# Graph layer on one core: 256-column weight matmuls joined into 512-column ones, degree quarters copied by ScalarE

## The edit

In blocks 2 to 6 the rounded and the rest parts of the weights lie side by side, so that one matmul of 512 columns multiplies the high part of `h` or of the product by both; the low part is multiplied by the rounded weights in 256 columns as before. Each tile then fills a PSUM bank of its own (banks 4 to 7) with two halves, and VectorE takes both: `take_own` has four operations in place of two, `join_rows` eight in place of four. In blocks 0 to 6 the fold of the degrees is no longer a matmul: ScalarE copies the four quarters of partitions of `part` beside each other (`gather_quarters`), VectorE sums them (`sum_columns`), and ScalarE copies the sums back to the quarters (`spread_columns`). Block 7 keeps the matmul.

```diff
@@ -54,7 +54,6 @@
 
     square_at = [(30, 31), (45, 49)] + [(o - 10, o - 9) for o in own_at[2:]]
     move_at = [32, 50] + [o - 8 for o in own_at[2:]]
-    degrees_at = [w + 1 for w in weigh_at[:-1]]
 
     product_at = [31, 46, 63, 75, 86] + [last_unit[q] + 3 for q in range(5, Q)]
 
@@ -63,6 +62,9 @@
     halves_at = [(38, 39), (57, 58)]
     flip_at = [40, 60, 65, 70, 82, 98, 114]
     runs_at = [41, 61, 69, 78, 89, 100, 115]
+    gather_at = [r + 2 for r in runs_at]
+    columns_at = [r + 3 for r in runs_at]
+    spread_at = [r + 4 for r in runs_at]
 
     norm_at = [0, 0, 1, 2] + [2 * p - 5 for p in range(4, PAIRS)]
 
@@ -90,8 +92,9 @@
         h_row = shared[:, 0, :].rearrange("p (r a f) -> p r a f", r=2, a=2)
         own = shared[:, 1, :].rearrange("p (t f) -> p t f", t=UI)
         total_dma = shared[:, 2:4, :].rearrange("p q (a r) -> p q a r", a=UJ)
-        w_hi = sb("w_hi", [P, KC, 2, F], F32R)
-        w_lo = sb("w_lo", [P, KC, 2, F], F32R)
+        w_parts = sb("w_parts", [P, KC, 2, 2, F], F32R)
+        w_hi = w_parts[:, :, :, 0, :]
+        w_lo = w_parts[:, :, :, 1, :]
         p_hi = sb("p_hi", [P, KC, R], F32R)
         p_lo = sb("p_lo", [P, KC, R], F32R)
 
...
+        quarters = sb("quarters", [32, 4, R // 32])
+        columns = sb("columns", [32, UI, 4])
...
@@ -171,6 +180,7 @@
 
         MAIN = [[0, 1], [2, 3]]
         SMALL = [4, 5]
+        WIDE = range(2, Q - 1)
         SUMMED = 7
 
         TAIL = [4, 5, 0, 1]
@@ -353,6 +363,22 @@
                         act.wait_ge(s_used, last_unit[q] + 1)
                     nc.scalar.activation(p_hi[:, k, :], banks[:, MAIN[q % 2][k], :], ACT.Copy).then_inc(s_phi, 1)
 
+            def gather_quarters(q):
+
+                act.wait_ge(s_part, q + 1)
+                if q >= 1:
+                    act.wait_ge(s_columns, q)
+                for n in range(4):
+                    nc.scalar.activation(quarters[:, n, :], part[32 * n:32 * n + 32, :], ACT.Copy).then_inc(s_gathered, 1)
+
+            def spread_columns(q):
+
+                act.wait_ge(s_columns, q + 1)
+                if q >= 1:
+                    act.wait_ge(s_deg, q)
+                for n in range(4):
+                    nc.scalar.activation(deg[32 * n:32 * n + 32, 2, :], columns[:, :, n], ACT.Copy).then_inc(s_spread, 1)
+
             def relu(q):
                 act.wait_ge(s_joined, q + 1)
                 nc.scalar.activation(own[:, :, :], own[:, :, :], ACT.Relu).then_inc(s_relu, 1)
@@ -380,8 +406,13 @@
                         product_high(q)
                     if s == weigh_at[q] + 8:
                         relu(q)
+                for q in range(Q - 1):
+                    if s == gather_at[q]:
+                        gather_quarters(q)
+                    if s == spread_at[q]:
+                        spread_columns(q)
             act.wait_ge(s_above, 1)
-            act.wait_ge(s_deg, 3 * Q)
+            act.wait_ge(s_deg, Q + 2)
             act.wait_ge(s_owned, Q)
             for t in (0, 1):
                 seeded = nc.scalar.activation(banks[:, TAIL[t], 0:F], own[:, t, :], ACT.Copy, scale=deg[:, 0, t:t + 1])
@@ -480,7 +511,7 @@
             def sum_runs(q):
                 dve.wait_ge(s_flipped, q + 1)
                 if q >= 1:
-                    dve.wait_ge(s_summed, q)
+                    dve.wait_ge(s_gathered, 4 * q)
                 nc.vector.tensor_reduce(part[:, :], total_dma[:, 0, 0, :].rearrange("p (c s) -> p c s", s=32), AX.X, ALU.add) \
                   .then_inc(s_part, 1)
 
@@ -511,17 +542,29 @@
                     nc.vector.tensor_tensor(p_lo[:, k, :], banks[:, MAIN[q % 2][k], :], p_hi[:, k, :].bitcast(F32),
                                             ALU.subtract).then_inc(s_plo, 1)
 
+            def sum_columns(q):
+                dve.wait_ge(s_gathered, 4 * q + 4)
+                if q >= 1:
+                    dve.wait_ge(s_spread, 4 * q)
+                nc.vector.tensor_reduce(columns[:, :, :].rearrange("p t n -> p (t n)"),
+                                        quarters[:, :, :].rearrange("p n c -> p c n"), AX.X, ALU.add).then_inc(s_columns, 1)
+
             def degrees(q):
-                dve.wait_ge(s_summed, q + 1)
-                if q == 0:
-                    dve.wait_ge(s_quarter, 5)
+                dve.wait_ge(s_spread, 4 * q + 4)
+                nc.vector.tensor_scalar(deg[:, 0, :], deg[:, 2, :], DEG_EPS, None, ALU.add).then_inc(s_deg, 1)
+                dve.wait_ge(s_deg, q + 1)
+                nc.vector.reciprocal(deg[:, 1, :], deg[:, 0, :]).then_inc(s_rdeg, 1)
+
+            def last_degrees():
+                dve.wait_ge(s_summed, 1)
+                dve.wait_ge(s_quarter, 5)
                 nc.vector.tensor_tensor(picked[:, :, :], banks[:, SUMMED, 0:R // 32].rearrange("p (t n) -> p t n", n=4),
                                         in_quarter[:, :, :], ALU.mult).then_inc(s_deg, 1)
-                dve.wait_ge(s_deg, 3 * q + 1)
+                dve.wait_ge(s_deg, Q)
                 nc.vector.tensor_reduce(deg[:, 2, :], picked[:, :, :], AX.X, ALU.add).then_inc(s_deg, 1)
-                dve.wait_ge(s_deg, 3 * q + 2)
+                dve.wait_ge(s_deg, Q + 1)
                 nc.vector.tensor_scalar(deg[:, 0, :], deg[:, 2, :], DEG_EPS, None, ALU.add).then_inc(s_deg, 1)
-                dve.wait_ge(s_deg, 3 * q + 3)
+                dve.wait_ge(s_deg, Q + 2)
                 nc.vector.reciprocal(deg[:, 1, :], deg[:, 0, :]).then_inc(s_rdeg, 1)
 
             def take_own(q):
@@ -529,6 +572,17 @@
                     dve.wait_ge(s_bsum, 1)
                 else:
                     dve.wait_ge(s_final, 16 * q)
+                if q in WIDE:
+                    for n in range(2):
+                        dve.wait_ge(s_own, 2 * q + n + 1)
+                        nc.vector.tensor_tensor(own[:, 2 * n:2 * n + 2, :], banks[:, 4 + 2 * n:6 + 2 * n, 0:F],
+                                                b_sum[:, :, :].broadcast_to([P, 2, F]), ALU.add).then_inc(s_main, 1)
+                    for n in range(2):
+                        dve.wait_ge(s_main, 3 * (q - 2) + n + 1)
+                        taken = nc.vector.tensor_tensor(own[:, 2 * n:2 * n + 2, :], banks[:, 4 + 2 * n:6 + 2 * n, F:2 * F],
+                                                        own[:, 2 * n:2 * n + 2, :], ALU.add)
+                    taken.then_inc(s_owned, 1)
+                    return
                 for n in range(2):
                     dve.wait_ge(s_own, 2 * q + n + 1)
                     if q == Q - 1:
@@ -543,6 +597,18 @@
                 dve.wait_ge(s_weighed, 2 * q + 2)
                 dve.wait_ge(s_owned, q + 1)
                 dve.wait_ge(s_rdeg, q + 1)
+                if q in WIDE:
+                    for half in range(2):
+                        if half == 1:
+                            dve.wait_ge(s_main, 3 * (q - 2) + 3)
+                        for t in range(UI):
+                            last = nc.vector.scalar_tensor_tensor(
+                                out=own[:, t, :], in0=banks[:, 4 + t, half * F:half * F + F], scalar=deg[:, 1, t:t + 1],
+                                in1=own[:, t, :], op0=ALU.mult, op1=ALU.add)
+                            if half == 0 and t == UI - 1:
+                                last.then_inc(s_main, 1)
+                    last.then_inc(s_joined, 1)
+                    return
                 for t in range(UI):
                     last = nc.vector.scalar_tensor_tensor(
                         out=own[:, t, :], in0=banks[:, SMALL[t // 2], (t % 2) * F:(t % 2 + 1) * F],
@@ -605,8 +671,10 @@
                         flip_sums(q)
                     if s == runs_at[q]:
                         sum_runs(q)
+                    if s == columns_at[q]:
+                        sum_columns(q)
                 for q in range(Q):
-                    if s == weigh_at[q] + 4:
+                    if s == weigh_at[q] + 4 and q < Q - 1:
                         degrees(q)
                     if s == weigh_at[q] + 5:
                         join_rows(q)
@@ -615,7 +683,7 @@
             sum_runs(Q - 1)
             dve.wait_ge(s_owned, Q)
             nc.vector.tensor_tensor(own[:, :, :], own[:, :, :], x_sb[:, (Q - 1) * UI:, :], ALU.add).then_inc(s_above, 1)
-            degrees(Q - 1)
+            last_degrees()
             dve.wait_ge(s_above, 1)
             for t in (2, 3):
                 seeded = nc.vector.tensor_scalar(banks[:, TAIL[t], 0:F], own[:, t, :], deg[:, 0, t:t + 1], None, ALU.mult)
@@ -699,6 +767,15 @@
                 else:
                     done.then_inc(s_used, 2)
 
+            def multiply_wide(t, hi, lo, w):
+
+                bank = banks[:, 4 + t, :]
+                for k in range(KC):
+                    nc.tensor.matmul(bank, hi(k), w_parts[:, k, w, :, :].rearrange("p l f -> p (l f)"), start=(k == 0), stop=False)
+                for k in range(KC):
```

(37 more changed lines are left out.)

## What the kernel has to compute

```python
h = jnp.maximum(_layernorm(x, axis=-1), 0.0)
deg = jnp.sum(adj, axis=1, keepdims=True) + 1e-05
h_neigh = (adj / deg) @ h
out = h_neigh @ W_neigh.T + b_neigh + h @ W_self.T + b_self
x = x + jax.nn.relu(out)
```

## The kernel as it stood

| what | value |
|---|---|
| median of 3 runs | 409.09 us (408.65 to 409.32) |
| profiled execution, its own time | 408.78 us |
| its span | 407.0 us |
| TensorE matmul busy | 401.8 us, 99%, 1941 matmuls |
| TensorE share of the chain that ended last | 98% |
| VectorE busy | 358.7 us, 88% |
| ScalarE busy | 257.1 us, 63% |
| ScalarE copy of 128x1024 (`adj_hi`, L308), mean | 1060 ns |
| ScalarE copy of 128x512 (`p_hi`, L354), mean | 595 ns |
| VectorE busy from 300 to 320 us | 19.64 us of 20 |
| VectorE's gap ahead of `p_lo` (L511) at 227.39 us | 1.21 us |

### Its profile

One profiled execution on the slowest core, in us unless ns is written; L12 is line 12 of the kernel. 1 busy time (PEld: TensorE's weight loads), 2 busy tenths in 40 slices (PEclk: granted clock), 3 DMA queues, 4 the chain that ended last, 5 costly groups with the idle time before them and its releaser, 6 DMA issues.

```text
span 407.0 us, 5646 instructions
## 1 busy us (share of the span) xinstructions
PE 401.8 (99%) x1941; PEld 337.9 (83%) x1941; DVE 358.7 (88%) x478; ACT 257.1 (63%) x330; POOL 78.1 (19%) x111
## 2 busy tenths in 40 slices
PE   7999999999999999999999999999999999999997
PEld 4888888888888888888888888888888888888886
DVE  5899999999999699598899897699969898669983
ACT  5787666738932469435957775493885585388511
POOL 4567776500000021000010010001000100000000
PEclk9999999999999999999999999999999999999999
DMA  8998999988988579987679779667895798846121
GB/s 311 402 305 328 324 313 294 261 240 206 281 242 244 145 221 212 323 284 209 213 202 305 204 197 297 236 179 176 203 372 210 154 304 238 242 174 204 51 81 52
DMA packets 28652, 96.05 MB, mean 236 GB/s; under 512 B 3152, under 2 KB 4688, under 8 KB 28624
## 3 DMA queue, kind: packets, MB, share of 16 engines
q1 hardware_dynamic: 22720, 75.64, 52.2%
q0 software_dynamic: 5328, 19.40, 25.3%
q10 hardware_dynamic: 576, 0.66, 0.5%
HBM read 87.82 MB, written 4.19 MB: 226 GB/s over the span
## 4 chain that ended last, share of the span: by engine, by line
PE 98%; DMA 1%; DVE 1%; ACT 0%; issue 0%; DVEq 0%; POOL 0%; POOLq 0%
PE banks L662 79%; PE banks L714 6%; PE banks L736 5%; PE banks L679 2%; PE banks L678 2%; PE banks L680 2%; PE banks L639 1%; DMA x_sb<-x_in 1%; PE banks L694 0%; PE banks L695 0%; PE banks L696 0%; DVE x_sb L628 0%; PE banks L750 0%; PE banks L726 0%; PE banks L754 0%; ACT shared L311 0%
## 5 line engine op out<-in xcount | busy, mean ns | idle before, releaser
L430 DVE TENSOR_TENSOR adj_lo<-adj_raw,adj_hi 128x1024 fp32r<-128x1024 f32 x127 | 154.1, 1216 | 21.8 <-ACT adj_hi L308 21.4
L308 ACT ACTIVATE adj_hi<-adj_raw 128x1024 fp32r<-128x1024 f32 x127 | 134.0, 1060 | 53.4 <-PE banks L662 42.8
L662 PE MATMUL banks<-adj_hi,h_hi 128*128 128x512 f32 x472 | 127.8, 392 | 0.0
L662 PE MATMUL banks<-adj_hi,h_lo 128*128 128x512 f32 x472 | 126.3, 389 | 0.0
L662 PE MATMUL banks<-adj_lo,h_hi 128*128 128x512 f32 x472 | 126.1, 389 | 0.0
L446 DVE TENSOR_TENSOR total<-total,adj_raw 128x1024 f32<-128x1024 f32 x90 | 109.6, 1218 | 0.0
L342 ACT ACTIVATE ht<-shared 32x512 fp32r<-32x512 f32 x128 | 80.8, 631 | 43.6 <-DVE shared L505 24.7
L662 PEld LDWEIGHTS banks<-adj_hi,h_lo 128*128 128x128 f32 x472 | 88.6, 188 | 18.7
L662 PEld LDWEIGHTS banks<-adj_lo,h_hi 128*128 128x128 f32 x472 | 88.6, 188 | 18.4
L662 PEld LDWEIGHTS banks<-adj_hi,h_hi 128*128 128x128 f32 x472 | 87.1, 188 | 17.7 <-issue 0.5
L262 POOL DMA_DIRECT2D total<-adj_in x12 | 10.3, 860 | 119.1 <-PE banks L662 119.1
(11 more groups left out here) (74 smaller groups left out, 315.3 us busy)
## 6 DMA issues: line engine op xcount, KB each, us to landing
adj_raw<-adj_in SPq DMA_DIRECT2D x128, 512.0 KB, 5.3
total<-adj_in POOLq DMA_DIRECT2D x16, 512.0 KB, 5.4
shared<-adj_in POOLq DMA_DIRECT2D x14, 512.0 KB, 7.7
x_sb<-x_in SPq DMA_DIRECT2D x14, 256.0 KB, 7.1
x_sb<-shared POOLq DMA_DIRECT2D x7, 512.0 KB, 7.3
rows_out<-x_sb SPq DMA_DIRECT2D x7, 512.0 KB, 3.0
x_sb<-x_in ACTq DMA_DIRECT2D x1, 256.0 KB, 4.9
shared<-w_neigh SPq DMA_DIRECT2D x1, 256.0 KB, 6.2
```

The costliest lines, as they stand in the source:

```text
L308: nc.scalar.activation(adj_hi[:, s % RING, :, :], adj_raw[:, s % RAW, :, :], ACT.Copy).then_inc(s_hi, 1)
L430: nc.vector.tensor_tensor(adj_lo[:, r, :, :], adj_raw[:, s % RAW, :, :], adj_hi[:, r, :, :].bitcast(F32), ALU.subtract).then_inc(s_lo, 1)
L662: done = nc.tensor.matmul(banks[:, MAIN[q % 2][k], :], m[:, j, k * P:(k + 1) * P], part[:, r, a, :], start=(j == 0 and stage == 0), stop=F ...
```

## Timing with the edit

The kernel now needs 0.58% more time.

The changed kernel took 411.31 us (410.82 to 412.29, 4 runs) against 408.87 us for the kernel before beside it (408.32 to 409.32, 4 runs): ratio 1.0058, 95% interval 1.0039 to 1.0076. The change makes the kernel slower, by 2.4 us between the medians of the first measurement and 1.0 us in the second.

What follows compares the result with a forecast made beforehand. The prediction took TensorE to bound the kernel: 409.1 us, less 2.2 for spared matmul time (1.2 wide, 1.0 degree), plus 0.7 for ScalarE's waits, gives about 407.6 us, range 406.7 to 409.2.

Steps and rivals of the forecast that it cites:

- The step that failed: VectorE in blocks 2 to 6: lead (about 2 us, steps 78 and 89) and gaps absorb some 15 us added.
- ScalarE's copies at units 63 to 66: Block 1's gather ahead of unit 64's adj_hi, then the spread two steps later: waits of 0.5 to 0.9 us, once.
- The saving of the wide matmuls: Own and weigh products of blocks 2 to 6: 80 joined pairs save about 0.015 us each, 1.2 us.
- The saving of the degree matmuls: Seven degree matmuls go from TensorE, each holding it for 0.14 us: 1.0 us saved.
- the rival in the prediction: Late adj_lo in five blocks, about 0.5 us each, ScalarE's waits doubled: about 410.5 us; slower by over 0.2%: 0.12.

Runs made afterwards that it cites:

- the kernel that had only the new layout: The kernel before, with only its buffers placed as in the changed kernel (weights' two parts side by side, two small buffers added): 409.03 us against 409.39, ratio 0.9993.

## Afterwards

### Why the prediction was wrong

The forecast was 407.6 us, 1.5 us faster; the kernel was slower, 411.31 us against 408.87 in one measurement (1.0058) and 410.38 against 409.39 in another (1.0025).

**The main cause** is VectorE's added work: two more operations in `take_own` and four more in `join_rows` for each of blocks 2 to 6. It makes TensorE wait at three places, 3.16 us in all. Counted as the longer distance between two starts of TensorE, they are 0.46 us ahead of block 2's weighing (2.72 to 3.18), 1.24 + 0.14 us at unit 79 (a unit is one of the 128 pieces of `adj`), which closes block 4, and 1.21 + 0.11 us at the last degree matmul. With these operations left out and the wide matmuls kept, the kernel took 406.75 us, 0.9935 of the kernel before, and the three waits were gone. With operations of the same number and shapes added to narrow matmuls, all else as in the changed kernel, it took 411.47 us with the three waits back, 2.9 us more than the 408.55 without these operations. With the wide matmuls and the added operations in blocks 3 to 5 alone it took 407.70 us with none of the three.

**The step that failed** was the expectation that VectorE's lead over TensorE, about 2 us at the tightest join, and its gaps would take the added operations off the path. Some 15 us of them went into the sum as 0 us. Their size was nearly right: forecast were 1.3 us in `take_own` and 1.9 in `join_rows` a block (five times that is 16, not 15), measured 1.19 and 1.69, 14.4 us in five blocks. VectorE's busy time grew by 11.9 us in the page, and TensorE came to wait 3.16 us for it. The lead was misread in three ways.

- At the join of block 2, I took VectorE's lead as about 2 us by the ordinary order of a unit, in which adj_lo is wanted by the last four of its twelve matmuls, 1.8 us after its start. But unit 79 closes block 4, and a closing unit mixes its three products: adj_lo is wanted at once. The slack was 240.43 - 240.00 = 0.43 us, and the join grew from 1.57 to 3.26 us, by 1.69. What is left, 1.26 us, is the measured 1.24. The join of block 3 shows the difference: before the change adj_lo of unit 90, an ordinary one, was also done 0.44 us ahead of the unit (275.96 and 276.40 us). After it adj_lo came 1.1 us behind the unit's start, 0.7 us before it was wanted, and cost nothing, as the prediction had it.
- At the end I looked at nothing. From about 360 us on VectorE works nearly without a gap, so most of what block 6's products add (2.9 us) is carried to the end. The degree sums, done at 394.00 us before, stood 1.36 us ahead of the matmul at 395.36. With ScalarE's copies but without the added operations they stood 0.84 us ahead. There VectorE had one gap of 0.81 us, ahead of 371.17 us, which the added operations fill; the other 2.0 us make the sums 1.15 us late. In the changed kernel they came at 397.74 and the matmul at 397.79. The 10 us lead in `adj_lo` that VectorE has there hides this, because the sums wait for the last unit's addition and not for TensorE.
- Ahead of block 2's weighing, the bias addition ended at 221.64 us for a product that began at 223.69: 2.0 us of slack. The two more operations take 1.2 us of it, and ScalarE's copies at units 63 to 66 had already made VectorE about 1.0 us late (its lead at unit 68 fell from 2.2 to 1.1 us). With the copies alone there is no such wait. Whether the added operations without the copies would have caused it was not tried.

That place, in the kernel before, then in the changed one, with TensorE's wait:

```profile
220.36 1.28 DVE L538 TENSOR_TENSOR shared<-banks,b_sum 128x512 f32<-128x512 f32 x2
```

```profile
223.03 1.28 DVE L578 TENSOR_TENSOR shared<-banks,b_sum 128x512 f32<-128x512 f32 x2
224.23 1.27 DVE L582 TENSOR_TENSOR shared<-banks,shared 128x512 f32<-128x512 f32 x2
```

```profile
225.65 0.70 PE L774 MATMUL banks<-w_parts,p_hi 128*128 128x512 f32 x2 [0.29 <-DVE shared L582]
```

The end of VectorE's degree sums in the kernel before, and TensorE's matmul:

```profile
393.31 0.69 DVE L484 TENSOR_REDUCE part<-shared 128x16 f32<-128x512 f32 x1
```

```profile
395.36 0.29 PE L726 MATMUL banks<-part,fold 128*128 128x16 f32 x2
```

The same in the changed kernel, from the last unit's addition on, and TensorE's wait for it:

```profile
393.25 1.22 DVE L477 TENSOR_TENSOR total<-total,adj_raw 128x1024 f32<-128x1024 f32 x1
394.39 1.28 DVE L592 TENSOR_TENSOR shared<-banks,b_sum 128x512 f32<-128x512 f32 x2
395.59 0.68 DVE L486 TENSOR_TENSOR sums<-total 128x512 f32<-128x512 f32 x1
396.30 0.71 DVE L509 STREAM_TRANSPOSE shared<-sums 128x512 f32<-128x512 f32 x1
397.05 0.69 DVE L515 TENSOR_REDUCE part<-shared 128x16 f32<-128x512 f32 x1
```

```profile
397.79 0.40 PE L806 MATMUL banks<-part,fold 128*128 128x16 f32 x2 [1.05 <-DVE part L515]
```

**ScalarE's copies at units 63 to 66**, four that gather and four that spread the degree sums of block 1, were forecast as waits of 0.5 to 0.9 us in all, once, and these came where they were put. Units 63 to 68 took 13.87 us before and 14.71 after, 0.84 us more, although a degree matmul (0.25 us) had gone, so the waits are 1.1 us. Unit 63, ahead of the first of them, took 3.47 us where it had taken 2.75. A copy of 32x16 takes more than the 0.15 to 0.2 us that I gave it. The four hold ScalarE for 0.95 us, 192.70 to 193.65:

```profile
192.70 0.93 ACT L372 ACTIVATE quarters<-part 32x16 f32<-32x16 f32 x4
193.65 1.06 ACT L318 ACTIVATE adj_hi<-adj_raw 128x1024 fp32r<-128x1024 f32 x1
```

TensorE came to that unit at 194.85 with this wait:

```profile
194.85 1.17 PE L730 MATMUL banks<-adj_hi,h_hi 128*128 128x512 f32 x4 [0.57 <-ACT adj_hi L318]
```

**The saving of the wide matmuls**, forecast at 1.2 us, is 0.10 us a product (2.87 to 2.78 us), 12 ns for each pair joined. Nine of the ten products show it, 0.85 us; block 2's weighing, which TensorE began behind a wait, took 2.87 us all the same. The units right behind the wide products are up to 0.02 us shorter, 0.14 us in all, which makes 1.0 us. The Trainium skill's page "TensorE: Matmul & The Clock Gate", in the section "Wait — 56ns, not 53.3ns?", puts the fixed cost of a matmul at the full clock at about 2.5 ns. By that page 80 pairs would give 0.2 us, an estimate; for these float32r matmuls the trace shows 12 ns, so it does not agree, and the measurement decides.

**The saving of the degree matmuls**, forecast at 0.14 us each, was too small. Units 74 and 75, with one of them in between, took 5.71 us before and 5.45 to 5.47 without it, 0.25 us less, since the unit behind a degree matmul is also 0.11 us longer. Seven give 1.7 us, not 1.0.

**The sum** from unit 34 on, with the kernel that had only the new layout (304.18 us) as the one to compare with: -1.0 for the wide matmuls, -1.5 for the six degree matmuls outside units 63 to 68, +0.8 for those units, +3.2 for the three waits, which is +1.5; 305.70 - 304.18 is 1.5. In the profile of the kernel before the same stretch was 304.74, with 0.57 us of lateness from unit 57 to block 1's weighing that the layout's trace and the changed kernel's do not have. Most of the rest of the 2.5 us between the two profiled executions is the start: TensorE took 92.03 us from unit 1 to 34 in the profile of the changed kernel and 90.24 in that of the one before, but 91.25 in another of the changed kernel and 90.2 to 91.4 in others with the same code there. The layout alone made no difference (0.9993), so the start is not part of the change; 10 runs of the changed kernel beside 19 of the one before gave 1.0 us. What makes the start wander stays open.

The direction was within sight: the rival in the prediction, VectorE's longer join making adj_lo late, is part of what happened, with 0.12 as the chance of slower. It cost 1.4 us at one join rather than 0.5 in each of five blocks; the other 1.8 us, ahead of block 2's weighing and of the last degree matmul, stood in no part of the prediction. The rival's own terms (2.5 us for the joins and ScalarE's 0.7 twice) give 410.8 us and not the 410.5 that it was put at.

### What to carry to other kernels

When work moves to an engine that is nearly full, do not compare its added time with its idle share. List the places where the bounding engine waits for it, and at each take the slack from the two timelines, by the operand that is wanted first in that very step: steps at a block's edge may want it earlier than the ordinary ones. Here the 60% of the added work that falls in blocks 3 to 5 cost nothing by itself (407.70 us, no wait for it), and all the cost came from blocks 2 and 6. An engine that works nearly without a gap up to the end carries an addition to the end, less the gaps that it fills, however long its lead over the others seems: here 2.0 of 2.9 us. For the bounding engine after a change, the Trainium skill's page "Perfetto Trace Analysis", in the section "Optimization Strategy", says to find its gaps within the stretch of interest and the semaphore that it waits on at each. This case's trace agrees: three gaps of TensorE, 1.08, 1.05 and 0.29 us, each ended by VectorE, led to the cause. Against such waits stands what a spared matmul had held its engine for, and here that was small: 12 ns for a joined pair and 0.25 us for a degree matmul.

### What the runs showed of the hardware

A float32 matmul of only 16 columns, put between the units, cost TensorE 0.25 us and not the 0.14 us between its start and the next: the unit behind it took 2.83 us instead of 2.72. Copies on ScalarE of 32x16 and 32x4 elements show 212 and 207 ns each in the profile and, four in a row, hold it 0.23 to 0.24 us each; a copy of 128x1024, 256 times the elements of the larger, takes 1060 ns.
